# Patch rows and first norm in five full tiles instead of six groups, and two expert chunks in two parts

## What was changed

The patch products, the first norm, its transposes and the sums for the residual go by five tiles. The first four hold a whole group of three pictures (114 rows) and the first 14 rows of one of pictures 12 to 15; the fifth holds the other 24 rows of those four pictures, 96 rows. From the key projection on, the groups are the old ones. So groups 4 and 5 need all five tiles, their values are copied to `vz` in two parts each, and their residuals are brought together in a new buffer `hx` by eight copies on the sync engine. The fifth tile's addends are set up by four small copies. In the first expert, chunks 2 and 3 of the first layer are computed for the slots of groups 0 to 3 first and for the other slots later. The table for gelu is loaded before the tokens are taken.

```diff
+TILES, TILE = 5, 128
+EXTRA = TILE - GT
+REST = S - EXTRA
+SPLIT = B - (TILES - 1)
+def tile_rows(t):
+    return TILE if t < TILES - 1 else (TILES - 1) * REST
+def tile_tokens(t):
+    if t < TILES - 1:
+        return [*range(GT * t, GT * t + GT), *range((SPLIT + t) * S, (SPLIT + t) * S + EXTRA)]
+    return [(SPLIT + j) * S + EXTRA + i for j in range(TILES - 1) for i in range(REST)]
+def tiles_of(g):
+    return g + 1 if g < TILES - 1 else TILES
...
+            def patch_rows(t):
+                a, n = KF * TILE * (t - 1), KF * tile_rows(t)
+                sp.dma_start(xps[:, a:a + n], xp[:, a:a + n]).then_inc(in_xp[t], 16)
...
-                sp.wait_ge(xv_done, g + 1)
+                sp.wait_ge(xv_done, tiles_of(g))
                 for f in range(2):
                     for b in range(pics(g)):
-                        sp.dma_start(vz[S * f:S * f + S, FIRST[g] + b, f, :],
-                                     xv[S * b:S * b + S, g, 128 * f:128 * f + 128]).then_inc(in_v[g], 16)
+                        to, cols = vz[S * f:S * f + S, FIRST[g] + b, f, :], slice(128 * f, 128 * f + 128)
+                        if g < TILES - 1:
+                            sp.dma_start(to, xv[S * b:S * b + S, g, cols]).then_inc(in_v[g], 16)
+                            continue
+                        j = FIRST[g] + b - SPLIT
+                        sp.dma_start(vz[S * f:S * f + EXTRA, FIRST[g] + b, f, :], xv[GT:TILE, j, cols]).then_inc(
+                            in_v[g], 16)
+                        sp.dma_start(vz[S * f + EXTRA:S * f + S, FIRST[g] + b, f, :],
+                                     xv[REST * j:REST * j + REST, TILES - 1, cols]).then_inc(in_v[g], 16)
+            def last_addends():
+                sp.wait_ge(rows_ready, 1)
+                for j in range(TILES - 1):
+                    sp.dma_start(adds[REST * j:REST * j + REST, 1, :], adds[EXTRA:S, 0, :]).then_inc(in_add, 16)
+            def last_residuals():
+                sp.wait_ge(hb_done, TILES)
+                for j in range(TILES - 1):
+                    r = S * (j % 2)
+                    sp.dma_start(hx[r:r + EXTRA, j // 2, :], hb[GT:TILE, j, :]).then_inc(in_hx, 16)
+                    sp.dma_start(hx[r + EXTRA:r + S, j // 2, :], hb[REST * j:REST * j + REST, TILES - 1, :]).then_inc(
+                        in_hx, 16)
...
+            last_addends()
             weights1(0)
...
+            last_residuals()
             for e in range(2, E):
...
-            half_variance(5, 0)
             divide_weights(3)
             value_rows(4)
             residual(4)
             divide_weights(4)
-            residual(5)
...
+            def take_tile(t):
+                n, g0 = tile_rows(t), SPLIT * S
+                act.wait_ge(xnt_ps[0], t + 1)
+                turned = bank[T_BANK[0][t]][:, 0:2 * n].rearrange("p (c t) -> p c t", c=2)
+                if t < TILES - 1:
+                    nc.scalar.activation(xnT[:, :, g0 + S * t:g0 + S * t + EXTRA], turned[:, :, GT:TILE], ACT.Copy)
+                    nc.scalar.activation(xnT[:, :, GT * t:GT * t + GT], turned[:, :, 0:GT], ACT.Copy).then_inc(
+                        xnt_done[0], 1)
...
+            nc.scalar.preload_act_table_set("gelu_and_others")
             take_tokens(0)
...
                     dve.wait_ge(o_ps, g + 1)
-                    dve.wait_ge(hb_done, g + 1)
-                    nc.vector.tensor_tensor(h[0:n, g, :], bank[O_BANK[g]][0:n, 0:D], hb[0:n, g, :],
+                    if g < TILES - 1:
+                        dve.wait_ge(hb_done, g + 1)
+                        rest = hb[0:n, g, :]
+                    else:
+                        dve.wait_ge(in_hx, 32 * (TILES - 1))
+                        rest = hx[0:n, g - TILES + 1, :]
...
-            add_rows(5, 0)
             newton_apply(4, 0)
-            row_stats(5, 0)
             normalise(4)
-            mean_var(5, 0)
             weight_sums(3)
             row_max(4)
-            newton_square(5, 0)
             weight_factors(3)
             subtract_max(4)
-            newton_apply(5, 0)
             add_rows(0, 1)
-            normalise(5)
...
+            def part1(c, lo, hi):
+                for k in range(2):
+                    last = mm(bank[F1_BANK[c]][:, lo:hi], w1s[:, 0, k, c * 128:c * 128 + 128], tokT[:, k, 0, lo:hi],
+                              k == 0, k == 1)
+                return last
...
-            pe.wait_ge(h_done[0], 4)
-            patches(5, range(0, 1))
...
-            patches(5, range(4, 6))
             weigh_values(0)
             scores(4)
...
+            pe.wait_ge(gather_act, 2)
+            pe.wait_ge(gather_dve, 2)
+            for c in (2, 3):
+                part1(c, 0, SLOTS_A)
             pe.wait_ge(gather_act, 3)
             pe.wait_ge(gather_dve, 3)
-            for c in range(NH):
+            for c in range(2):
+                chunk1(0, c)
+            for c in (2, 3):
+                part1(c, SLOTS_A, SLOTS).then_inc(f1_ps, 1)
+            for c in range(4, NH):
```

More of the change, by code:

```diff
@@ L40 @@
 SET_ROWS = [sum(PICS[a:b]) * E for a, b in SETS]
+SLOTS_A = FIRST[SETS[0][1]] * CAP
 C_ID, C_KM, C_PAT, C_ZM, C_D38, C_LM, C_E8, C_I64 = 0, 128, 132, 162, 165, 203, 216, 224
@@ L45, with norm_rows @@
 C_END = C_CM + 8 * S
+TILES, TILE = 5, 128
[10 more added lines that the diff above has]
+    return g + 1 if g < TILES - 1 else TILES
+def norm_rows(g, norm):
+    return rows(g) if norm else tile_rows(g)
 def pics(g):
@@ L96, in tower @@
         causalb = constb[:, C_CM - C_E8:C_CM - C_E8 + 8 * S]
[L98 to L102, removed]
+        front = sb("front", [128, KF, TILE + D])
+        wls = front[:, :, TILE:TILE + D]
+        posf = sb("posf", [POS_ROWS, TILE + D])
+        xps = sb("xps", [128, KF * (TOK - TILE)])
         adds = sb("adds", [128, 2, D])
         add_a, add_b = adds[:, 0, :], adds[:, 1, :]
+        add_last = adds[0:tile_rows(TILES - 1), 1, :]
         eps = sb("eps", [128, 1])
@@ L120, in tower @@
         hb = sb("hb", [128, G, D])
+        hx = sb("hx", [2 * S, 2, D])
         xn = sb("xn", [128, G, D])
@@ L128, in tower @@
         rstd = sb("rstd", [128, G])
-        xv = sb("xv", [128, G, D])
+        xv = sb("xv", [128, TILES, D])
         xnT = sb("xnT", [128, 2, TOK])
@@ L173, in tower @@
         WARM_BANK = 0
-        PATCH_BANK = (6, 7, 2, 7, 6, 7)
-        T_BANK = ((6, 6, 2, 2, 2, 2), (6, 7, 6, 7, 2, 6))
+        PATCH_BANK = (6, 7, 2, 7, 6)
+        T_BANK = ((6, 6, 2, 2, 2), (6, 7, 6, 7, 2, 6))
         K_BANK = (6, 2, 2, 6, 6, 2)
@@ L191, in tower @@
         in_pos, in_pos_rest = sem("in_pos"), sem("in_pos_rest")
-        in_xp = [None] + [sem(f"in_xp{g}") for g in range(1, G)]
+        in_xp = [None] + [sem(f"in_xp{t}") for t in range(1, TILES)]
+        in_add, in_hx = sem("in_add"), sem("in_hx")
         in_w1 = [sem(f"in_w1_{i}") for i in range(NBUF)]
@@ L237, in _ @@
             sp.dma_start(posf[0:POS_HALF, :], pos[0:POS_HALF, :]).then_inc(in_pos, 16)
-            def patch_rows(g):
-                a = KF * (row0(g) - GT)
-                sp.dma_start(xps[:, a:a + KF * rows(g)], xp[:, a:a + KF * rows(g)]).then_inc(in_xp[g], 16)
+            def patch_rows(t):
+                a, n = KF * TILE * (t - 1), KF * tile_rows(t)
+                sp.dma_start(xps[:, a:a + n], xp[:, a:a + n]).then_inc(in_xp[t], 16)
             patch_rows(1)
@@ L248, in _ @@
             patch_rows(4)
-            patch_rows(5)
             sp.dma_start(rws[:], rw).then_inc(in_rw, 16)
@@ L308, in half_variance @@
             def half_variance(g, norm):
-                n = rows(g)
+                n = norm_rows(g, norm)
                 pool.wait_ge(mv_done[norm], g + 1)
                 if norm == 1:
-                    pool.wait_ge(nt_done[0], g + 1)
+                    pool.wait_ge(nt_done[0], tiles_of(g))
                 nc.gpsimd.tensor_scalar(hve[0:n, g:g + 1], mv[0:n, g, 1:2], -0.5, -0.5 * EPS, ALU.mult,
@@ L317, in value_rows @@
             def value_rows(g):
-                n = rows(g)
+                n = tile_rows(g)
                 pool.wait_ge(xn_done[0], g + 1)
@@ L327, in residual @@
                     pool.wait_ge(in_bu, 16)
-                nc.gpsimd.tensor_tensor(hb[0:rows(g), g, :], h[0:rows(g), g, :], bus[0:rows(g), :],
+                n = tile_rows(g)
+                nc.gpsimd.tensor_tensor(hb[0:n, g, :], h[0:n, g, :], bus[0:n, :],
                                         ALU.add).then_inc(hb_done, 1)
@@ L345, in normalise @@
                 pool.wait_ge(rstd_done[1], g + 1)
-                pool.wait_ge(xnt_ps[0], g + 1)
-                pool.wait_ge(xv_done, g + 1)
+                pool.wait_ge(xnt_ps[0], tiles_of(g))
+                pool.wait_ge(xv_done, tiles_of(g))
                 nc.gpsimd.tensor_scalar(xn[0:n, g, :], h[0:n, g, :], mv[0:n, g, 0:1], rstd[0:n, g:g + 1],
@@ L378, in _ @@
             half_variance(1, 1)
-            value_rows(5)
             divide_weights(6)
@@ L422, in first_rstd @@
```

(78 more changed lines are left out.)

## What the kernel has to compute

```python
x = patches(x)                                     # (16, 36, 768)
h = concat([cls, x @ W_lin.T + b_lin]) + position  # (16, 37, 256)
h = concat([cls_tok, h])                           # (16, 38, 256)

n = layernorm(h)                                   # first norm
q, k, v = heads(n) @ Wq.T, heads(n) @ Wk.T, heads(n) @ Wv.T
attn = softmax(causal(q k * 256 ** -0.5))          # per picture and head, 38 x 38
h = h + (attn @ v) @ Wu.T + bu                     # residual

n = layernorm(h)                                   # second norm
scores = softmax(n @ router_w.T)
gate, idx = top_k(scores per picture and expert, 10)
y = gelu(n[idx] @ w1[e] + b1[e]) @ w2[e] + b2[e]
h = h + scatter_add(idx, y * gate)
```

## The kernel as it stood

| what | before |
|---|---|
| time, median of 3 | 152.36 us |
| profiled execution, its time | 152.53 us |
| its span | 150.4 us |
| PE busy | 142.8 us (95%) |
| DVE busy | 67.2 us (45%) |
| ACT busy | 60.4 us (40%) |
| POOL busy | 36.2 us (24%) |
| patch matmuls of groups 1 to 5, x60 | 15.7 us |
| stores of the output, issue to landing | 2.1 us |
| longest waits of PE: for DVE `shared` (gates), for DVE `tokT` (tokens) | 1.2 us, 0.7 us |
| granted TensorE clock over the span | 1.00 |

### Its profile

How to read it: one execution, slowest core, us unless ns; L and a number is a source line. 1 busy time by engine, 2 the same in 40 slices (tenths; PEclk the granted TensorE clock), 3 DMA queues, 4 the chain that set the end, 5 groups by cost and what they waited for, 6 DMA issues and landing times.

```text
span 150.4 us, 3488 instructions
## 1 busy us (share of the span) xinstructions
PE 142.8 (95%) x1384; PEld 125.7 (84%) x1384; DVE 67.2 (45%) x207; ACT 60.4 (40%) x163; POOL 36.2 (24%) x54
## 2 busy tenths in 40 slices
PE   6889999999999999989999999999999999999991
PEld 4557767667789788878999999999998999999970
DVE  1036889999999488950412011010256210202152
ACT  0313259586786633128550715325033043260040
POOL 8215405676374976080000000000000000000000
PEclk9999999999999999999999999999999999999999
DMA  5999828001622898000430965929270000000005
GB/s 140 350 387 391 355 53 284 2 24 37 219 99 42 342 425 333 7 0 4 137 142 0 303 259 174 383 39 434 89 279 0 4 0 0 0 2 4 0 18 148
DMA packets 7328, 22.23 MB, mean 148 GB/s; under 512 B 1184, under 2 KB 4624, under 8 KB 5264
## 3 DMA queue, kind: packets, MB, share of 16 engines
q1 hardware_dynamic: 6192, 20.66, 37.9%
q10 hardware_dynamic: 1120, 1.35, 2.7%
HBM read 20.76 MB, written 0.62 MB: 142 GB/s over the span
## 4 chain that ended last, share of the span: by engine, by line
PE 80%; DVE 8%; DMA 5%; ACT 2%; SPq 2%; issue 2%; DVEq 0%; ACTq 0%
PE psum L1024 80%; DMA xps<-xp_dram 5%; DVE hb L1003 2%; DVE xn L659 1%; ACT L594 1%; SPq L236 1%; DVE pr L682 1%; DVE mx L675 0%; DVE stat L635 0%; DVE sc L742 0%; DVE rstd L653 0%; DVE tokT L828 0%; ACT lex L488 0%; SPq L241 0%; DVE zr L753 0%
## 5 line engine op out<-in xcount | busy, mean ns | idle before, releaser
L594 ACT ACTIVATE km<-psum,b1s 128x160 f32<-128x160 f32 x64 | 24.9, 395 | 40.3 <-PE psum L1024 34.2
L1024 PE MATMUL psum<-tokT,w1s 128*128 128x160 f32 x256 | 38.0, 300 | 0.9 <-DVE tokT L828 0.7
L1024 PEld LDWEIGHTS psum<-tokT,w1s 128*128 128x128 f32 x256 | 35.5, 190 | 1.4 <-issue 0.9
L1024 PE MATMUL psum<-km,w2s 128*128 128x160 f32 x256 | 35.9, 299 | 0.0
L1024 PEld LDWEIGHTS psum<-km,w2s 128*128 128x128 f32 x256 | 35.1, 190 | 0.2 <-issue 0.2
L990 DVE TENSOR_SCALAR xps<-psum,b2s 128x120 f32<-128x120 f32 x16 | 5.5, 343 | 50.5 <-PE psum L1024 50.5
L1024 PE MATMUL psum<-front,xps 128*114 128x256 f32 (+1 forms) x60 | 15.7, 386 | 0.1
L334 POOL TENSOR_TENSOR pr<-pr,wrec 128x608 f32<-128x608 f32 x8 | 9.7, 1210 | 8.5 <-DVE wrec L696 8.4
L1024 PEld LDWEIGHTS psum<-front,xps 128*114 128x114 f32 (+1 forms) x60 | 9.0, 165 | 2.9 <-issue 0.7
L446 ACT ACTIVATE km<-psum,const 128x228 f32<-128x228 f32 (+1 forms) x20 | 7.3, 422 | 0.5 <-PE psum L1024 0.5
L348 POOL TENSOR_SCALAR xn<-h,mv,rstd 114x256 f32<-114x256 f32 (+1 forms) x6 | 7.3, 1225 | 0.4
(11 more groups left out here) (106 smaller groups left out, 181.0 us busy)
## 6 DMA issues: line engine op xcount, KB each, us to landing
w1s<-w_dram SPq DMA_DIRECT2D x8, 1024.0 KB, 7.5
w2s<-w_dram SPq DMA_DIRECT2D x8, 1024.0 KB, 5.0
xps<-xp_dram SPq DMA_DIRECT2D x3, 342.0 KB, 7.4
vz<-xv SPq DMA_DIRECT2D x32, 19.0 KB
front<-fr_dram ACTq DMA_DIRECT2D x3, 185.0 KB, 4.0
front<-fr_dram SPq DMA_DIRECT2D x3, 185.0 KB, 3.8
xps<-xp_dram SPq DMA_DIRECT2D x2, 228.0 KB, 9.0
out_dram<-hb SPq DMA_DIRECT2D x4, 112.0 KB, 2.1
```

What stands on the lines that cost most here:

```text
L594: nc.scalar.activation(gT[:, e % 2, c, :], bank[F1_BANK[i % 4]][:, 0:SLOTS], ACT.Gelu, bias=b1s[:, e * NH + c:e * NH + c + 1]).then_inc(ge ...
L1024: return nc.tensor.matmul(out_, lhsT, rhs, start=start, stop=stop, **kw)
```

## Forecast, written ahead of the run

The prediction took VectorE's chain, made to wait for the sync engine's serial copies, as the bound: 152.4 + 2.3 (later row maximum) - 0.2 (early gelu table), given as 154.3, forecast 154.2 us, range 151.6 to 155.6.

## Timing with the edit

New time over old: 1.040, so slower.

| what | before | after |
|---|---|---|
| time | 152.30 us (152.04 to 152.71) | 158.04 and 158.84 us |
| ratio | | 1.040, 95% interval 1.037 to 1.043 |
| profiled execution, its time | 152.53 us | 158.04 us |
| its span | 150.4 us | 156.2 us |
| granted TensorE clock, mean | 1.00 | 0.963 |

What follows compares the result with a forecast made beforehand.

Steps and rivals of the forecast that it cites:

- the extra copies of the sync engine: Before the second norm: 24 copies in a row land the residuals at 55.2 us, row maximum 2.3 us later.
- the length of one copy: On the sync engine: 0.61 us each, from twelve value copies that took 7.34 us before the change.
- The sum itself: Whole kernel: 152.4, plus 2.3 for the later row maximum, minus 0.2 for the early gelu table, given as 154.3 us.
- The way to a gain that was named: Sync engine: small copies issue in 0.4 us, residuals land in time, 2.3 us come through, giving 150.0 us; faster 0.23.
- a term for work taken off TensorE: First norm: TensorE loses twelve matmul records, about 3 us, largely beside VectorE's chain.
- The gain in the first norm: One group less takes about 2.3 us off VectorE's chain; left alone, the second norm comes 2 to 2.5 us earlier.
- The expert part: First expert: chunk split fills a 0.68 us wait but adds about 0.7 us, no gain; early gelu table gains 0.2 us.

## Afterwards

### Why the direction was right and the size wrong

**The main cause was foreseen.** The prediction was that the extra copies of the sync engine would delay the residuals of groups 4 and 5, and with them the router. They did, and this is the main cause of the 4%: VectorE waited 4.33 us for the residual copies ahead of its add for group 4, and this add went from 52.50 to 58.44 us, by 5.9 us, and the span grew by 5.8, from 150.4 to 156.2 us. With the eight residual copies left out the kernel took 152.68 us; with the extra copies alone added to the kernel before it took 160.47 us; with the residual copies ahead of the value copies it took 159.71 us, the wait having moved to the last values.

**The step that failed is the length of one copy.** The prediction took 0.61 us for each, from copies of 38 rows. The new ones carry 14 or 24 rows and took 0.76 and 0.72 us to issue; with the gaps, 24 of them took 18.8 us instead of 14.9. The residuals were there at 58.4 us and not at 55.2, and the router's row maximum behind them stood at 59.45 us and not at 56.3. That is 3.1 us of the miss. The sum itself has a slip: 152.4 + 2.3 - 0.2 is 154.5 and not 154.3 us, and the forecast says 154.2. The remaining part of the miss lies behind the row maximum: from there to the end of the span the changed kernel took 96.8 us, and with the residual copies left out 95.8, which goes with the clock at half behind the wait. The measured time, 4.0% above before, lies beyond the range's upper end of 155.6 us. The way to a gain that was named, small copies that issue in 0.4 us like weight loads, is the opposite of what came: copies of fewer rows took longer.

The Trainium skill, page "DMA: Bandwidth & Descriptors", section "Why a DMA increments its semaphore by 16 and not by 1", says that such a copy is spread over the largest number of engines, at most 16, that divides both sides' outer sizes: 2 for 38 rows, 12 for 24 and 14 for 14, 16 for 128. The trace has 0.57, 0.72 and 0.76 us for the first three, so it grows with that number, but 0.42 us for weight loads of 128 rows. Whether the number of engines is what sets the time of an issue, no run here shows.

**A second cost was not in the prediction.** It had a term for work taken off TensorE and none for what the gap does to the clock. From 25 to 32 us TensorE was busy for 5.1 of 7 us instead of all 7, and the granted clock was then at half from 32 to 38 us. In the profiled execution of the changed kernel this fall cost nothing that shows, since VectorE waited for the residual copies until 58.4 us in any case. The clock fell again, to a mean of 0.74 from 60 to 65 us, behind TensorE's wait of 3.5 us for the residuals. There the output projection took 1.86 us instead of 1.05, and the router's matmul began 1.42 us after its input's operation had begun, instead of 0.3. The first fall shows its price once the copies are out of the way. With the residual copies issued by GpSimd the kernel took 152.04 us in its one execution near full clock and 155.92 to 160.11 us in three with a lower one; with twelve idle matmuls where the patches had been, on another chip, ten of eleven executions were between 152.18 and 153.32 us. That the missing matmuls caused the fall is supported by this and not settled. By the Trainium skill, page "TensorE: Matmul & The Clock Gate", section "Part 1: The HAM clock gate (the "warmup" mystery)", the lower clock is the default and activity releases it; this trace agrees, in that each fall followed idle time of TensorE. But idle time did not always bring a fall: in the kernel with the residual copies left out TensorE was busy for 5.4 of the same 7 us and its clock stayed at 1.00.

**The gain in the first norm was overrated.** The prediction expected 2 to 2.5 us if nothing stood against it. With the residual copies out and the clock at 1.00, the row maximum of the sixth pair stood at 37.71 us against 37.69 before, and the time was no better. It was about 1 us above the 151.66 us that the kernel before took with the change in the expert part alone, so the five tiles cost time even then. VectorE had less to do but waited 0.93 and 0.33 us for TensorE in the place of the removed work, for which there are two likely reasons: the output projection now stands ahead of the key projection and waits 0.50 us for its operand, and the larger first loads landed 0.8 us later in the mean of the profiles. Neither was tested alone.

**The expert part was underrated.** Splitting two chunks of the first expert and loading the gelu table early was taken as worth 0.2 us. Alone it took the kernel from 152.15 to 151.66 us, a ratio of 0.996. The extra small matmuls go into a wait of 0.68 us that was there anyway and is gone in that kernel's trace.

### What to carry to other kernels

Count the small copies that one engine issues between the moment their source is ready and the moment their result is wanted, and price each by its own shape: 24 copies of 14 and 24 rows took 18.8 us here, for 304 KB in all. When rows are packed into fuller tiles, the unpacking is such a list; spread it over engines that are idle, or leave the tiles alone. And before matmuls are taken out of a stretch where TensorE waits on others, look at what the clock does behind the new gap, in several executions: the same kernel, with its residual copies on GpSimd, took 152.04 us in one and 160.11 in another.

### What the runs showed of the hardware that was not expected

- Issuing a copy took the sync engine 0.57 us for 38 rows, 0.72 for 24 and 0.76 for 14, and 0.42 us for a load of 1 MB. GpSimd issued the same 14 and 24 rows in 0.56 and 0.53 us each, landing about 2 us after the issue.
- The Trainium skill, page "DMA: Bandwidth & Descriptors", section "Issuing engines are not separate DMA queues", says that issuing on several engines only saves the time to initiate the copies, "which is usually small relative to the DMA itself". Here that time was 0.76 us beside about 2 us to landing, and 24 issues in a row led to a wait of 4.33 us on VectorE and to TensorE's longest wait, 3.5 us.
- Idle matmuls did not always keep the clock up: with thirteen of them placed in the second gap it was at 0.50 from 55 to 60 us. TensorE had waited 1.15 us just ahead of them and been busy for 3.85 of the 5 us from 50 us on; that this brought the fall is likely and not shown.
